# First-layer value bias on VectorE, low parts of the values on GpSimd, and tile 15 turned by copies in a two-layer attention kernel

### What does this kernel compute?

```python
def layer(x, cooccur, wq, bq, wk, bk, wv, bv, scale):
    q = x @ wq.T + bq
    k = x @ wk.T + bk
    v = x @ wv.T + bv
    att = softmax(einsum('ac,bc->ab', q, k) * scale, axis=-1)
    att = att + cooccur
    return relu(att @ v)

h = layer(x, adj, wq0, bq0, wk0, bk0, wv0, bv0, scale) + (x @ wres.T + bres)
h = layer(h, adj, wq1, bq1, wk1, bk1, wv1, bv1, scale) + h
out = layernorm(x + h)          # x (2048, 256), adj (2048, 2048), all float32
```

### What was edited?

In the first layer the value product has no bias in it: VectorE adds the bias from a broadcast tile to the values in PSUM and writes the sums to `y`, ScalarE takes their high part from there, and GpSimd the low part. The banks come free when the sum is made. The second layer's values stay as they were. Tile 15 is combined in `mix` like the others and goes to `bands` by sixteen direct copies: four of ScalarE's, eight DMAs of SyncE's queue, four DMAs that ScalarE issues; VectorE transposes it. TensorE's sixteen transposes, VectorE's four copies out of PSUM and ScalarE's reordering of the adjacency go. VectorE takes the low parts of blocks 45 to 47 and 56, which GpSimd took, and GpSimd takes that of 44. The row constants of both layers come from one product behind the first queries (before: two groups of four products). The first queries wait for the high part of x first, and for the low part later.

```diff
 def by_dve(jj):
-    return (GROUPS - 1) * BLOCKS <= jj < ENTRIES and jj % 2 == 1 or jj >= LAYERS * ENTRIES - QUARTER
+    if jj < (GROUPS - 1) * BLOCKS:
+        return jj > (GROUPS - 1) * BLOCKS - QUARTER
+    if jj == (GROUPS - 1) * BLOCKS + 2 * QUARTER:
+        return True
+    return jj < ENTRIES and jj % 2 == 1 or jj >= LAYERS * ENTRIES - QUARTER
...
+        def v_sum(pair):
+            return y[:, 2 * (pair % 2):2 * (pair % 2) + 2]
...
+        def lent(i):
+            return BANDS - 1 if i < BANDS - 1 else BANDS - 2
...
             def spread_last(n):
...
-                        if b != i:
+                        if b != i and not (n == TILES - 1 and b == lent(i)):
...
             for n in range(ALL):
-                if n == ALL - 1:
+                if by_scratch(n):
+                    spread(n)
+                else:
                     spread_last(n)
-                elif by_copies(n):
-                    spread(n)
-                    sp.wait_ge(own_copied, COPIED[n] * BANDS)
-                else:
-                    sp.wait_ge(adj_ordered, n // TILES + 1)
+                    sp.wait_ge(last_banded, DMA * BANDS * (BANDS - 1) * (n // TILES + 1))
+                sp.wait_ge(own_copied, (n + 1) * BANDS)
...
+            def keep_v_lo(pair):                                   # GpSimd
+                pool.wait_ge(v_hi, pair + 1)
+                at = slice(2 * pair, 2 * pair + 2)
+                pool.tensor_tensor(v_hl[:, 1, at], v_sum(pair), v_hl[:, 0, at].bitcast(F32), ALU.subtract).then_inc(v_lo_pool, 1)
...
+            def keep_v_hi(pair):                                   # ScalarE
+                act.wait_ge(v_added, pair + 1)
+                nc.scalar.activation(v_hl[:, 0, 2 * pair:2 * pair + 2], v_sum(pair), ACT.Copy).then_inc(v_hi, 1)
...
             def copy_own(n, parts=range(BANDS)):
...
+                    if n == TILES - 1:
+                        b = lent(i)
+                        act.dma_start(band(bands, i)[:, n % SLOTS, b], band(mix, b)[:, n % SLOTS, i * BANK:(i + 1) * BANK])\
+                            .then_inc(last_banded, DMA)
...
-            order_adj(TILES - 1)
             split_x1(0)
             softmax(TILES - 1)
-            quarter(TILES)
+            j0 = BLOCKS * (GROUPS - 1) - QUARTER
+            keep_hi(j0)
+            keep_hi(j0 + 1)
+            copy_own(TILES - 1, (0,))
+            keep_hi(j0 + 2)
+            copy_own(TILES - 1, (1,))
+            keep_hi(j0 + 3)
+            copy_own(TILES - 1, (2, 3))
...
+            def add_bias(pair, bank_pair):                         # VectorE
+                dve.wait_ge(row_term_kept, pair + 1)
+                if pair == 0:
+                    dve.wait_ge(v_bias_loaded, DMA)
+                if pair >= 2:
+                    dve.wait_ge(v_lo_pool, pair - 1)
+                nc.vector.tensor_tensor(v_sum(pair), bank_pair[:, :, 0:D], v_bias[:].unsqueeze(1).broadcast_to([P, 2, D]),
+                                        ALU.add).then_inc(v_added, 1)
...
             finish(TILES - 1)
+            for jj in range(BLOCKS * (GROUPS - 1) - QUARTER + 1, BLOCKS * (GROUPS - 1)):
+                keep_lo(jj)
             turn_tile(TILES - 2)
             keep_z(GROUPS - 2)
             turn_tile(TILES - 1)
...
             def queries(gg, pair):                                 # TensorE
...
-                    pe.wait_ge(x_lo, CC)
+                    pe.wait_ge(x_hi, CC)
...
+                        if gg == 0 and jc == 0 and b:
+                            pe.wait_ge(x_lo, CC)
...
             def values(layer, pair, bank_pair):
...
-                        if i == 0:
-                            nc.tensor.matmul(bank_pair[:, k, 0:D], ones[:], bv_hl[:, layer], start=False, stop=False)
+                        if layer and i == 0:
+                            nc.tensor.matmul(bank_pair[:, k, 0:D], ones[:], bv_hl[:], start=False, stop=False)
...
             for jj in range(j0 - QUARTER, j0):
                 mix_block(jj)
-            turn_last(TILES - 1)
             queries(GROUPS, first_pair)
```

More of the change, by code:

```diff
@@ L54, in by_dve, with by_scratch @@
 def by_dve(jj):
-    return (GROUPS - 1) * BLOCKS <= jj < ENTRIES and jj % 2 == 1 or jj >= LAYERS * ENTRIES - QUARTER
+    if jj < (GROUPS - 1) * BLOCKS:
[3 more added lines that the diff above has]
+    return jj < ENTRIES and jj % 2 == 1 or jj >= LAYERS * ENTRIES - QUARTER
 LO_BY_DVE = [sum(by_dve(k) for k in range(jj + 1)) for jj in range(LAYERS * ENTRIES)]
[L61 to L67, removed]
+def by_scratch(n):
+    return n % TILES != TILES - 1
+BOUNCED = [sum(by_scratch(k) for k in range(n + 1)) for n in range(ALL)]
+BOUNCED_OF_SLOT = [sum(by_scratch(k) for k in range(n % SLOTS, n + 1, SLOTS)) for n in range(ALL)]
 LO_BY_POOL = [jj + 1 - LO_BY_DVE[jj] for jj in range(LAYERS * ENTRIES)]
@@ L92, in two_layer_attention @@
         ones = sb("ones", [P, P], F32R)
-        bv_hl = sb("bv_hl", [P, LAYERS, D], F32R)
+        bv_hl = sb("bv_hl", [P, D], F32R)
+        v_bias = sb("v_bias", [P, D])
         b_col = sb("b_col", [P, LAYERS, 2, CC])
@@ L96, in two_layer_attention @@
         bias_prod = sb("bias_prod", [P, LAYERS, CC])
+        bias_sum = sb("bias_sum", [P, LAYERS])
         q_bias = sb("q_bias", [P, LAYERS, CC])
@@ L123, in two_layer_attention @@
         wres_hl = flat[:, 12 * D:16 * D].rearrange("p (h c n) -> p h c n", h=2, c=CC)
-        bv_raw = y[0:2, 0:LAYERS]
-        bv_hi, bv_lo = (q_hl[0:2, 1, 0, c].rearrange("p (l n) -> p l n", l=LAYERS) for c in range(CC))
+        bv_raw = x1T[0:2, CC - 1, N - D:N]
+        bv_hi, bv_lo = (q_hl[0:2, 1, 0, c, 0:D] for c in range(CC))
         scratch = nc.dram_tensor("band_scratch", (SLOTS, CHUNKS, P, BANK), F32).ap()
@@ L199, in two_layer_attention @@
         consts_made, bias_prod_made = sem("consts_made"), sem("bias_prod_made")
+        bias_sum_made = sem("bias_sum_made")
         w_turned, nat_hi, nat_lo = sem("w_turned"), sem("nat_hi"), sem("nat_lo")
@@ L209, in two_layer_attention @@
         v_made, v_hi, v_lo = sem("v_made"), sem("v_hi"), sem("v_lo")
+        v_bias_loaded, v_added, v_lo_pool = sem("v_bias_loaded"), sem("v_added"), sem("v_lo_pool")
         row_term_kept = sem("row_term_kept")
@@ L266, in spread @@
                 for i in range(CHUNKS):
-                    sp.wait_ge(bounced[i], len(others(i)) * DMA * COPIED[n])
+                    sp.wait_ge(bounced[i], len(others(i)) * DMA * BOUNCED[n])
                     for at in others(i):
@@ L315, in _ @@
                 if n == TILES - 1:
-                    sp.wait_ge(bv_made, 1)
+                    sp.wait_ge(v_lo_pool, TILES // 2)
                     for g in range(GROUPS):
@@ L337, in _ @@
             pool.memset(bv_hl[:].bitcast(F32), 0.0).then_inc(consts_made, 1)
-            for i, b in enumerate((rows[0], rows[2])):
-                pool.dma_start(bv_raw[:, i], b.partition_broadcast(2)).then_inc(bv_loaded, DMA)
+            pool.dma_start(v_bias[:], rows[0].partition_broadcast(P)).then_inc(v_bias_loaded, DMA)
+            pool.dma_start(bv_raw, rows[2].partition_broadcast(2)).then_inc(bv_loaded, DMA)
             def split_x(g):
@@ L374, in add_x @@
                                        ALU.add).then_inc(x_added, 1)
+            def keep_v_lo(pair):
+                pool.wait_ge(v_hi, pair + 1)
+                at = slice(2 * pair, 2 * pair + 2)
+                pool.tensor_tensor(v_hl[:, 1, at], v_sum(pair), v_hl[:, 0, at].bitcast(F32), ALU.subtract).then_inc(v_lo_pool, 1)
             split_x(2)
             pool.wait_ge(consts_made, 5)
+            for pair in range(LAG):
+                keep_v_lo(pair)
             for jj in range(ENTRIES):
@@ L380, in _ @@
                     keep_lo(jj)
+                if jj in (2 * QUARTER - 1, 3 * QUARTER - 1, 4 * QUARTER - 1):
+                    keep_v_lo(LAG - 1 + jj // QUARTER)
                 if jj >= (GROUPS - 1) * BLOCKS + 6 and jj % GROUP == 2:
@@ L413, in keep_fold, with keep_row_consts @@
                 nc.scalar.activation(wv_hl[:, layer, 0, :, D:WIDE], ps[:, :, D:WIDE], ACT.Copy).then_inc(m_hi, 1)
[L415 to L418, removed]
+            def keep_row_consts():
+                act.wait_ge(const_folded, 1)
+                nc.scalar.activation(row_const[:], bias_ps(0)[:, 4:4 + LAYERS], ACT.Copy, scale=Q_SCALE).then_inc(row_const_made, 1)
             def split_x(g):
@@ L425, in split_bv @@
             def split_bv():
-                act.wait_ge(bv_loaded, LAYERS * DMA)
+                act.wait_ge(bv_loaded, DMA)
                 nc.scalar.activation(bv_hi, bv_raw, ACT.Copy).then_inc(bv_split, 1)
@@ L446, in keep_r @@
                     act.wait_ge(bres_loaded, DMA)
+                if g == GROUPS - 1:
+                    act.wait_ge(bv_made, 1)
                 for cc in range(CC):
@@ L462, in keep_q, with keep_row_term, keep_v @@
                                          bias=q_bias[:, gg // GROUPS, cc:cc + 1]).then_inc(q_hi, 1)
```

(105 more changed lines are left out.)

17 lines of the change are left out of this document (4 added, 13 removed).

### Where does the old version spend its time?

How to read it: one execution, slowest core, us unless ns; L and a number is a source line. 1 busy time by engine, 2 the same in 40 slices (tenths; PEclk the granted TensorE clock), 3 DMA queues, 4 the chain that set the end, 5 groups by cost and what they waited for, 6 DMA issues and landing times.

```text
span 440.0 us, 6705 instructions
## 1 busy us (share of the span) xinstructions
PE 432.4 (98%) x2184; PEld 366.1 (83%) x2184; DVE 346.5 (79%) x626; ACT 275.4 (63%) x449; POOL 188.1 (43%) x199
## 2 busy tenths in 40 slices
PE   8999999999999999999999999999999999999995
PEld 7888887888888888887879888888888888888885
DVE  3767999777677677799954699688588878888894
ACT  4665576667354766693522668567677757777762
POOL 1200003344144444456883004555155535555793
PEclk9999999999999999999999999999999999999999
DMA  8948888889798879888031579888978987898631
GB/s 260 251 122 239 245 234 233 236 227 243 205 231 237 226 211 241 236 230 185 0 97 48 164 218 257 234 240 238 254 182 244 245 238 210 220 240 232 209 89 48
DMA packets 47042, 90.18 MB, mean 205 GB/s; under 512 B 9372, under 2 KB 19488, under 8 KB 42912
## 3 DMA queue, kind: packets, MB, share of 16 engines
q1 hardware_dynamic: 46288, 89.62, 75.6%
q10 hardware_dynamic: 656, 0.14, 0.2%
q0 software_dynamic: 64, 0.00, 0.0%
HBM read 63.25 MB, written 25.69 MB: 202 GB/s over the span
## 4 chain that ended last, share of the span: by engine, by line
PE 79%; DVE 9%; DMA 3%; ACT 3%; POOL 2%; issue 2%; SPq 1%; POOLq 0%; DVEq 0%; ACTq 0%
PE psum L1094 34%; PE psum L1114 15%; PE psum L1148 13%; PE psum L1151 8%; PE psum L1071 4%; PE psum L1061 4%; DVE chunk_max L751 2%; DVE turned L813 2%; DVE mix L781 1%; DMA band_scratch<-mix 1%; POOL ring L349 1%; DVE probs L775 1%; DMA turned<-x_columns 1%; ACT probs L494 1%; POOL x1T L373 1%
## 5 line engine op out<-in xcount | busy, mean ns | idle before, releaser
L349 POOL TENSOR_TENSOR ring<-turned,ring 128x512 fp32r<-128x512 f32 x116 | 153.2, 1352 | 221.2 <-ACT ring L485 221.2
L1094 PE MATMUL psum<-x_hl,q_hl 128*128 128x512 f32 x768 | 181.0, 390 | 0.5 <-ACT probs L494 0.3
L1094 PEld LDWEIGHTS psum<-x_hl,q_hl 128*128 128x128 f32 x768 | 142.6, 188 | 30.3 <-issue 1.7
L494 ACT ACTIVATE probs<-psum,exp_bias 128x2048 f32<-128x2048 f32 x32 | 63.1, 1973 | 87.5 <-DVE exp_bias L761 87.4
L1114 PE MATMUL psum<-ring,v_hl 128*128 128x512 f32 x384 | 90.2, 391 | 0.4 <-POOL ring L349 0.2
L781 DVE SCALAR_TENSOR_TENSOR mix<-probs,inv_sum,mix 128x512 f32<-128x512 f32 x124 | 87.1, 765 | 1.1
L751 DVE TENSOR_REDUCE chunk_max<-psum 128x1 f32<-128x512 f32 x128 | 80.4, 678 | 7.4 <-PE psum L1094 7.1
L1114 PEld LDWEIGHTS psum<-ring,v_hl 128*128 128x128 f32 x384 | 71.6, 188 | 16.7 <-POOL ring L349 1.9
L503 ACT ACTIVATE bands<-mix 32x512 f32<-32x512 f32 x124 | 77.9, 628 | 10.6 <-DVE mix L781 7.8
L485 ACT ACTIVATE ring<-turned 128x512 fp32r<-128x512 f32 x128 | 71.9, 622 | 19.3 <-PE psum L1114 8.5
L813 DVE STREAM_TRANSPOSE turned<-bands 128x512 f32<-128x512 f32 x124 | 77.0, 678 | 2.6 <-ACT bands L503 1.3
(11 more groups left out here) (87 smaller groups left out, 278.4 us busy)
## 6 DMA issues: line engine op xcount, KB each, us to landing
mix<-adj SPq DMA_DIRECT2D x128, 256.0 KB, 5.5
band_scratch<-mix SPq DMA_DIRECT2D x60, 192.0 KB, 4.0
bands<-band_scratch SPq DMA_DIRECT2D x60, 192.0 KB, 2.9
band_scratch<-mix SPq DMA_DIRECT2D x60, 128.0 KB, 3.8
bands<-band_scratch SPq DMA_DIRECT2D x60, 128.0 KB, 2.7
band_scratch<-mix SPq DMA_DIRECT2D x60, 64.0 KB, 3.6
bands<-band_scratch SPq DMA_DIRECT2D x60, 64.0 KB, 2.7
y<-x_columns SPq DMA_DIRECT2D x8, 256.0 KB, 3.3
```

The lines of the kernel that those rows point to most:

```text
L349: pool.tensor_tensor(ring_block(jj, 1), turned_block(jj), ring_block(jj, 0).bitcast(F32), ALU.subtract).then_inc(pool_lo, 1)
L494: nc.scalar.activation(to, of, ACT.Exp, bias=exp_bias[:, n % 2:n % 2 + 1], scale=1.0, accum_out=row_sum[:, n % 2:n % 2 + 1]).then_inc(expe ...
L1094: ins = nc.tensor.matmul(psum[:, c, :], q_hl[:, gg % 2, a, jc, t * P:(t + 1) * P], x_hl[:, b, jc, c * BANK:(c + 1) * BANK], start=(i == 0 ...
```

### What were the times without the change?

| | |
|---|---|
| time, median of 3 runs | 441.13 us (440.71 to 442.03) |
| the profiled execution: its time, its span | 441.8 us, 440.0 us |
| TensorE busy (PE) | 432.4 us, 98% |
| VectorE busy (DVE) | 346.5 us, 79% |
| ScalarE busy (ACT) | 275.4 us, 63% |
| GpSimd busy (POOL) | 188.1 us, 43% |
| granted TensorE clock | 1.00 of full speed |
| chain of work that ended last | TensorE 79%, VectorE 9%, DMA 3%, ScalarE 3%, GpSimd 2% |

### What was predicted before the run?

TensorE, busy 98% of the span, was taken to bound the kernel. Gains of 1.5 us at the start, 0.7 us for six bias products and 1.2 us at tile 15 sum to 3.4 us: 437.7 us, between 436.2 and 440.0 us.

### What happened to the run time?

New time over old: 0.9952, so close to no change.

The changed kernel took 438.89 us (median of 12 runs, 438.11 to 440.54) beside 441.04 us of the kernel before (12 runs, 440.70 to 442.16): ratio 0.9952, interval 0.9940 to 0.9965, which is 2.15 us. The profiled execution took 439.47 us, with a span of 437.7 us (before: 441.8 and 440.0).

A forecast was written before the change was run, and what follows sets the result against it.

The forecast's parts named there:

- at most 4.2 us: Whole kernel: upper bound from sixteen bias products (1.9 us), sixteen transposes (1.9 us) and the first queries' wait (0.39 us).
- the 0.39 us of the first queries: At the start: TensorE stood 0.39 us for the low part of x, and the queries no longer wait for it.
- the start, predicted at 1.5 us: Up to the first mixing, about 74 us: VectorE no longer waits for ScalarE's 0.59 us values copy; 1.5 us gain.
- The one wait for the exponential: Before the first mixing: scores follow the softmax, TensorE waits 0.27 us, and shorter products would lengthen this.
- 0.7 us for the last six bias products: Behind the start: six bias products fewer on TensorE, at 0.12 us from one start to the next; 0.7 us gain.
- tile 15, predicted at 1.2 us: Tile 15: without TensorE's transposes the next mixing could begin 1.9 us sooner; less a 0.7 us stall, 1.2 us gain.
- The rival: Tile 15: sixteen copies land late, VectorE turns it about 5 us later, kernel takes 442.6 us; chance of slower 0.06.
- the 206 us: Tile 15: VectorE first turns tile 14 and keeps group 2's sums, so turning begins at about 206 us, as before.
- The stall of 0.7 us: Tile 15: turning starts no sooner and its first low part comes from GpSimd, 3.00 us for two; 0.7 us stall.

### Why the prediction held, and which of its terms were mis-sized

**The main cause.** The kernel became 0.48% faster (438.89 against 441.04 us; ratio 0.9952, interval 0.9940 to 0.9965) because TensorE, which is busy 98% of the span, got less to do: sixteen bias products and sixteen transposes less. The traces show it by the distance between the first starts of two tiles' scores. With both put back and all else of the change kept, the stretch from tile 0's scores to tile 16's took 209.22 us, against 209.57 us in the kernel before and 207.39 us in the changed one: 1.83 of the 2.18 us are TensorE's own time. Without the part from tile 5 to tile 6, which differs between executions by more than that, 2.25 of 2.42 us return. A smaller part of the gain lies ahead of tile 0, at the first queries (below).

**Right: direction and range.** 437.7 us was predicted with a range of 436.2 to 440.0 us, on the ground that at most 4.2 us come off TensorE and not all of it arrives. About half arrived, 2.15 us.

**Came, though hidden in the first two traces: the 0.39 us of the first queries.** They no longer wait for the low part of x, and yet they start at 10.04 us in the trace before and in the one after. But x came later in the second. ScalarE's copy of its high part, before and after:

```profile
7.94 1.15 ACT L423 ACTIVATE x_hl<-turned 128x512 fp32r<-128x512 f32 x2 [1.28 <-DMA turned<-x_columns]
8.35 1.15 ACT L450 ACTIVATE x_hl<-turned 128x512 fp32r<-128x512 f32 x2 [1.87 <-DMA turned<-x_columns]
```

From this copy's start to the first queries it is 2.10 us before and 1.69 us after, and 1.69 us in the traces of all six other kernels and executions that have this part of the change: 0.41 us less. In these seven traces the copy starts between 7.42 and 8.63 us. The changed kernel issues the load of the broadcast bias ahead of that of x; whether this delays x is not shown, as the kernel before has one trace.

**Right in size, wrong in its reason: the start, predicted at 1.5 us with the 0.39 us in it.** Counted from x's copy to tile 5's scores 1.54 us were gained: the 0.41 us, 0.14 us between the queries and tile 0's scores, and 0.99 us between the scores of tiles 0 and 5. But the prediction said that the scores follow the softmax, so that shorter products would only lengthen TensorE's wait, and that VectorE, no longer waiting for ScalarE's copy of the values, would bring the gain. With one product of nearly the old size put back into every value tile and VectorE's new order kept, the stretch from tile 0 to 5 took 50.81 us, against 50.00 us changed and 50.99 us before: 0.81 us came from the products, 0.18 us from the rest, and with TensorE's transposes of tile 15 put back as well (50.97 us) only 0.02 us from the rest. The one wait for the exponential that the prediction saw, 0.27 us at tile 2, vanished, and another of 0.59 us appeared at tile 4. That the size fits is luck.

**Not seen: the first mixing.** TensorE waits there for tile 3, whose combined rows come back over DRAM. The trace's chain of the changed kernel (start, length, what):

```profile
58.64 5.91 DMA band_scratch<-mix
64.57 0.32 SPq L286
...
69.83 0.86 issue
70.69 0.72 DVE turned L851
...
71.52 0.64 ACT ring L522
...
72.22 1.31 POOL ring L367
73.53 0.04 issue
73.58 2.58 PE psum L1160 x10
```

A write of 5.91 us, the reading back, and then turning, high part and low part, one after the other: what TensorE saves ahead of this can go into the wait. From tile 5's scores to tile 6's the changed kernel took 13.79 us, 0.24 us more than before, although the bias products of a value pair and the row constants' products were gone from it. With value pair 5 moved ahead of the mixing the stretch took 12.36 us. So of the 1.13 us by which tile 5's scores came sooner in this trace, 0.24 were given back. How much it is differs between executions. In another one of the same kernel, with 16.26 us there, it was all of the gain and more. In the run with TensorE's transposes put back, which has the same program up to there, it was nothing: the stretch took 13.36 us, VectorE did not wait for tile 3's rows, and TensorE waited 0.58 us for a low part which GpSimd took behind the low part of the values (69.59 to 70.90 us), work that the change gave it.

**About right: 0.7 us for the last six bias products.** From tile 6 to tile 15, with four of them, 0.58 us were gained (four at 0.12 us are 0.48); with products of nearly the old size put back the stretch took 0.35 us more than in the changed kernel.

**Mis-sized: tile 15, predicted at 1.2 us.** It gained 0.85 us. With the transposes and the rest of the old way put back the stretch from its scores to tile 16's took 38.05 us instead of 37.18, so the gain is tile 15's. Of the five traces with the new way four took 37.04 to 37.18 us, and the second one of the changed kernel 37.82, with a wait of TensorE of 0.48 us for a low part of VectorE's. The rival, copies that land late and cost 5 us, did not come: VectorE begins turning tile 15 at 204.58 us, at once behind its sums of group 2, and with the 1.47 us gained by then this is the 206 us at which the prediction had it. The stall of 0.7 us was sized well: 0.16 us for the first high part and 0.55 us for the low part, 0.66 us by the distance between starts. What the sum lacked are two things: the transposes occupied TensorE for 1.67 us of its time, not 1.9, and the mixing of blocks 44 to 47 waits 0.29 us for a low part which VectorE now takes behind tile 15's combination, 0.15 us by the starts (1.67 - 0.66 - 0.15 = 0.86).

The sum by the starts in the two traces: 0.14 us ahead of tile 0, 0.99 to tile 5, -0.24 at the first mixing, 0.58 to tile 15 and 0.85 to tile 16, together 2.32 us, where 3.4 us were predicted. Of the difference 0.41 us are x's later arrival in the second trace, 0.35 us tile 15, and most of the rest the first mixing.

What stays open is what the rest of the change is worth alone, with all of TensorE's bias products and transposes back: between 0.2 and 1.6 us by the times (ratio 0.9980, 0.9963 to 0.9996). By the traces it is about 0.9 us: 0.58 us from x's copy to tile 0's scores (7.53 against 8.11 us) and 0.35 us from there to tile 16's. The second figure hangs on the first mixing; without it 0.17 us are left, no more than two traces of the same program part differ.

### What carries over to other kernels?

When an engine is busy 98% of the span, count what its shorter work really frees by the distance between starts, and then follow it to the next place where that engine waits for a chain of others: a saving ahead of a transfer that ends late can be given back there, and filling the wait with work that has to be done anyway (here a pair of values) took it away in the trace, if not measurably in the time. Whether a wait for an input has shrunk is read from that input's arrival on, not from the start of the span: x's copy starts at times up to 1.2 us apart here, in programs that do the same up to it. To tell parts of some tenths of a microsecond apart, compare stretches between the same marks in the traces: the times of whole runs, with intervals of 0.3% and more, could not order these kernels.

### What did the runs show of the hardware?

The granted TensorE clock fell in the middle of a program that is busy 98%: in one execution of the changed kernel TensorE stood 1.63 us and, after four products, its weight loads 0.56 us; the stretch from 74 to 76 us then has a mean clock of 0.67 and that from 76 to 78 us 0.50, the lower of its two levels (1.2 of 2.4 GHz), with 7 products started in those 2 us instead of 10. In the first trace of the changed kernel, with waits of 0.76 and 0.56 us there, it stayed at 1.00, and so it did with 1.05 and 0.55 us in the run with products put back for value pairs 0 to 4. So a wait for data can cost more than its length. Of the first measurement's twelve executions of the changed kernel the three slowest, 440.05 to 440.54 us, have a mean granted clock of 0.995 or 0.996 and the other nine at least 0.998; where it fell in them no trace shows. By the Trainium skill, "TensorE: Matmul & The Clock Gate", Part 1 ("The HAM clock gate"), the gate passes half of the pulses when TensorE has not been busy of late; the trace with the fall agrees.

VectorE and GpSimd held each other up where tile 15 is combined. Of the four operations of L825 (VectorE's multiplying and adding) the changed kernel's trace has the shortest at 736 ns, the median at 744 and the longest at 1783 ns; the second line is GpSimd's low part of block 44:

```profile
L825 DVE SCALAR_TENSOR_TENSOR mix<-probs,inv_sum,mix x4: 736/744/1783, 195.3 to 198.3; 128x512 f32<-128x512 f32 x4
195.65 1.54 POOL L367 TENSOR_TENSOR ring<-turned,ring 128x512 fp32r<-128x512 f32 x1 [1.92 <-ACT ring L522]
```

GpSimd's subtraction of block 44 runs from 195.65 to 197.19 us in that time, 1.54 us against a mean of 1.34 us of its group. The other four traces with this way of tile 15 have one VectorE operation of 1.78 to 1.79 us there too. The Trainium skill, "SBUF — State Buffer", section "SBUF: two separate sides", says that the two engines share a pair of ports which one instruction holds to its end, against VectorE's operations with two inputs in SBUF. The trace agrees: the long one took the 1.04 us more (1783 - 744 ns) while GpSimd's was running.
